# Heads of a latent attention: how the row maxima get into the query tile, and VectorE's order in a round

**Trace summary.** The page is one execution under the profiler, slowest core; times in us unless marked ns, Lnnn a source line. Parts: engine busy times, 40 slices in busy tenths (PEclk is TensorE's granted clock), DMA queues, the critical chain, the costliest instruction groups (busy, mean ns, idle before and its releaser), DMA issues.

```text
span 913.1 us, 19073 instructions
## 1 busy us (share of the span) xinstructions
PE 893.2 (98%) x6877; PEld 819.2 (90%) x6877; DVE 684.3 (75%) x1090; ACT 629.5 (69%) x1097; POOL 487.4 (53%) x330
## 2 busy tenths in 40 slices
PE   8999999999999999999999999999999999999997
PEld 7998888888887899999999999987789999899997
DVE  6457676668546578888888888986978888887754
ACT  5524434575435678888888889886678787887862
POOL 0220000135344897686877868773276667376663
PEclk9999999999999999999999999999999999999999
DMA  8565775777754898656556565556143343224221
GB/s 334 211 240 193 294 276 226 285 274 307 273 190 122 228 314 249 207 185 187 181 180 211 183 187 178 181 189 228 50 139 137 140 164 113 93 94 183 93 93 47
DMA packets 80792, 174.83 MB, mean 191 GB/s; under 512 B 7728, under 2 KB 57680, under 8 KB 78160
## 3 DMA queue, kind: packets, MB, share of 16 engines
q1 hardware_dynamic: 80016, 173.63, 55.1%
q10 hardware_dynamic: 704, 0.23, 0.1%
HBM read 161.51 MB, written 11.53 MB: 190 GB/s over the span
## 4 chain that ended last, share of the span: by engine, by line
PE 84%; DVE 6%; ACT 4%; DMA 3%; issue 2%; SPq 0%; DVEq 0%; POOL 0%; ACTq 0%
PE bank L51 21%; PE bank L53 20%; PE bank L52 20%; PE bank L1427 3%; PE bank L1456 3%; PE bank L1457 3%; PE bank L579 3%; PE bank L1861 2%; PE bank L2148 2%; PE bank L1472 2%; DMA ring<-in_L_xattn_Wq_dram 1%; PE bank L1439 1%; PE bank L337 1%; DVE runmax L2439 1%; PE bank L1107 1%
## 5 line engine op out<-in xcount | busy, mean ns | idle before, releaser
L1038 POOL TENSOR_TENSOR wl<-ring,wh 128x1024 fp32r<-128x1024 f32 x68 | 162.1, 2410 | 0.0
L51 PE MATMUL bank<-act_all,W_all 128*128 128x256 f32 (+1 forms) x512 | 153.6, 300 | 1.4 <-POOL W_all L2389 1.0
L51 PE MATMUL bank<-act_all,wh 128*128 128x256 f32 x512 | 146.0, 285 | 0.8 <-DVE qq L1667 0.8
L52 PE MATMUL bank<-act_all,wh 128*128 128x256 f32 x512 | 144.1, 281 | 0.0
L53 PE MATMUL bank<-act_all,wl 128*128 128x256 f32 x512 | 143.6, 281 | 0.0
L53 PE MATMUL bank<-act_all,W_all 128*128 128x256 f32 (+1 forms) x512 | 143.6, 280 | 0.0
L543 POOL TENSOR_TENSOR xa_WT_l<-ring,xa_WT_h 128x1024 fp32r<-128x1024 f32 x16 | 43.7, 2750 | 172.9 <-ACT xa_WT_h L538 163.1
L2389 POOL TENSOR_TENSOR W_all<-rnd,W_all 128x512 fp32r<-128x512 f32 x72 | 92.3, 1293 | 56.5 <-ACT W_all L2274 51.3
L1674 DVE TENSOR_TENSOR pl<-bank,ph 128x512 f16<-128x512 f32 x128 | 88.1, 688 | 42.2 <-ACT ph L1603 38.0
L1035 POOL CAST wh<-ring 128x1024 fp32r<-128x1024 f32 x68 | 69.2, 1047 | 66.9 <-PE bank L53 64.7
L51 PEld LDWEIGHTS bank<-act_all,W_all 128*128 128x128 f32 x512 | 96.6, 189 | 2.6 <-POOL W_all L2389 1.6
(11 more groups left out here) (279 smaller groups left out, 2605.9 us busy)
## 6 DMA issues: line engine op xcount, KB each, us to landing
ring<-in_ctx_dram SPq DMA_DIRECT2D x16, 2048.0 KB, 7.8
ring<-in_L_attn_Wq_rope_dram SPq DMA_DIRECT2D x32, 1024.0 KB, 6.5
ring<-in_L_ffn_W_dram SPq DMA_DIRECT2D x14, 2048.0 KB, 7.6
panel<-in_L_ffn_W_dram SPq DMA_DIRECT2D x48, 512.0 KB, 4.2
w1p<-in_L_ffn_W_dram SPq DMA_DIRECT2D x16, 512.0 KB, 4.2
ring<-in_L_xattn_Wq_dram SPq DMA_DIRECT2D x2, 2048.0 KB, 11.8
ring<-in_L_xattn_Wk_dram SPq DMA_DIRECT2D x2, 2048.0 KB, 7.8
ring<-in_L_attn_Wo_dram SPq DMA_DIRECT2D x4, 1024.0 KB, 5.6
```

The source lines that it names most:

```text
L51: pe.matmul(out, lh, rh, start=start, stop=False, skip_group_check=True)
L52: pe.matmul(out, lh, rl, start=False, stop=False, skip_group_check=True)
L1038: pool.tensor_tensor(half_of(l, i), half_of(r, i), f32(half_of(h, i)), ALU.subtract).then_inc(w_lo, 1)
```

**Starting point.**

| | before |
|---|---|
| time, median of 3 runs | 914.42 us (914.36 to 915.12) |
| the profiled execution: its own time, its span | 915.0 us, 913.1 us |
| busy share of the span: TensorE matmul, VectorE, ScalarE, GpSimd | 98%, 75%, 69%, 53% |
| granted TensorE clock, mean over the span | 0.998 |
| chain that ended last: TensorE, VectorE, ScalarE, DMA, issue | 84%, 6%, 4%, 3%, 2% |
| busy from 350 to 550 us, inside the heads: TensorE, VectorE, ScalarE, GpSimd | 200.0, 168.7, 172.5, 151.4 us |

**Computes.**

```python
c_q, c_kv = x @ Wq_down, x @ Wkv_down
q_c = (c_q @ Wq_up).reshape(b, s, 128, 8);  k_c = (c_kv @ Wk_up).reshape(b, s, 128, 8)
v_c = (c_kv @ Wv_up).reshape(b, s, 128, 8)
q_r = (x @ Wq_rope).reshape(b, s, 128, 64); k_r = x @ Wk_rope
scores = (einsum("bqhd,bkhd->bhqk", q_c, k_c) + einsum("bqhd,bkd->bhqk", q_r, k_r)) / (8 + 64) ** 0.5
out = einsum("bhqk,bkhd->bqhd", softmax(scores), v_c).reshape(b, s, 1024) @ Wo
```

**Change tried.** The two tiles of maxima become two halves of one tile of 128 columns, the one that held the bias rows `b1`, cleared when the heads begin; the maxima of the two row blocks of a group stand 32 columns apart, and one transpose turns both. ScalarE copies the two results, 128 elements each, side by side into a tile `mrow`, ahead of the fourth exponential of the round instead of behind it; GpSimd spreads `mrow` to the four heads of the query tile, between the high and the low halves of its weight split. VectorE takes the first maximum of a group before the fourth low part of the round in front, stages the outputs before the third low part, and takes the maxima of a `W1` panel behind the second maximum of an even round instead of at the end of an odd one. Two semaphores are merged into one, `bias_ready`, which changes no order; these lines are left out below.

```diff
@@ -94,7 +94,8 @@
         ident = sb(top, "ident", [P, P])
         zero = sb(top, "zero", [P, HALF], F32R)
         bqc, bkc, b2c = (sb(top, n, [P, KT]) for n in ("bqc", "bkc", "b2c"))
-        b1rows = sb(top, "b1rows", [NF, P])
+        rows_of_b1 = sb(top, "rows_of_b1", [P, P])
+        b1rows = rows_of_b1[0:NF, :]
         b1c = sb(top, "b1c", [P, NF])
         stats = sb(top, "stats", [P, QT, 2, 6])
         mv = sb(top, "mv", [P, QT, 2])
...
@@ -979,7 +980,7 @@
             qrope, qmix = ([q[:, i, :, :] for q in qq] for i in range(2))
 
 
-            nmax = [sb(ml, f"nmax{i}", [P, QT, GROUP]) for i in range(2)]
+            nmax = [rows_of_b1[:, 64 * i:64 * (i + 1)].rearrange("p (t h) -> p t h", t=QT) for i in range(2)]
 
             def value_part(kt, half, i):
                 n = NHEADS // 2
@@ -1027,12 +1028,14 @@
             def half_of(tile, half):
                 return tile[:, 4 * half:4 * half + 4, :]
 
-            def split_w(pool, g):
+            def split_w(pool, g, between=None):
 
                 landed(pool, g % 2, USE_ROPE + g // 2)
                 h, l, r = wh[g % 2], wl[g % 2], rope_raw(g % 2)
                 for i in range(2):
                     pool.tensor_copy(half_of(h, i), half_of(r, i)).then_inc(w_hi, 1)
+                if between is not None:
+                    between()
                 for i in range(2):
                     pool.wait_ge(w_hi, g * 2 + i + 1)
                     pool.tensor_tensor(half_of(l, i), half_of(r, i), f32(half_of(h, i)), ALU.subtract).then_inc(w_lo, 1)
@@ -1188,6 +1191,7 @@
             q_ready, q_hi, q_cp, q_lo = sem("q_ready"), sem("q_hi"), sem("q_cp"), sem("q_lo")
             mix_ready = [sem(f"mix_ready{b}") for b in range(QBUF)]
             mx_ready, nm_ready, nt_ready, m_row = sem("mx_ready"), sem("nm_ready"), sem("nt_ready"), sem("m_row")
+            m_small = sem("m_small")
             st_ready, ex_ready, p_hi, p_lo = sem("st_ready"), sem("ex_ready"), sem("p_hi"), sem("p_lo")
             val_mid, val_ready, pv_ready = sem("val_mid"), sem("val_ready"), sem("pv_ready")
             o_staged, o_norm = sem("o_staged"), sem("o_norm")
@@ -1299,6 +1303,7 @@
                 for buffers, p in ((wh, "h"), (wl, "l")):
                     buffers.append(sb(hd, f"w{p}1", [P, KT, GC], F32R))
                 w1p = sb(hd, "w1p", [P, D])
+                mrow = sb(hd, "mrow", [P, T])
                 LATE = IN_Q + NCTX
                 ph, pl = ([sb(hd, f"p{n}{i}", [P, GROUP, QT, T], F16) for i in range(2)] for n in "hl")
                 pv_parts = [sb(hd, "pv_parts", [P, 4, T]), rows_q]
@@ -1434,10 +1439,9 @@
                             return
                         pe.wait_ge(nm_ready, (g + 1) * GROUP)
                         if g:
-                            pe.wait_ge(m_row, g)
-                        for t in range(QT):
-                            last = pe.transpose(bank[2][0:GROUP, t * P:(t + 1) * P], nmax[g % 2][:, t, :], ident[:, :])
-                        last.then_inc(nt_ready, 1)
+                            pe.wait_ge(m_small, g * QT)
+                        both = rows_of_b1[:, 64 * (g % 2):64 * (g % 2) + 32 + GROUP]
+                        pe.transpose(bank[2][0:32 + GROUP, 0:P], both, ident[:, :]).then_inc(nt_ready, 1)
 
                     def scores_k(g, h):
 
@@ -1496,7 +1500,7 @@
                             pe.wait_ge(q_lo, NG * GROUP)
                         elif first == 0:
                             pe.wait_ge(nm_ready, NG * GROUP)
-                            pe.wait_ge(m_row, NG)
+                            pe.wait_ge(m_small, NG * QT)
                         for s in range(first, end):
                             wo_product(s // 2, q, s % 2)
 
@@ -1580,9 +1584,11 @@
                         if not valid(g):
                             return
                         act.wait_ge(nt_ready, g + 1)
-                        act.activation(qmix[g % QBUF][96:100, :, :],
-                                       bank[2][0:GROUP, 0:T].unsqueeze(1).to_broadcast([GROUP, GROUP, T]), ACT.Copy,
-                                       bias=SHIFT / RSQRT).then_inc(m_row, 1)
+                        if g:
+                            act.wait_ge(m_row, g)
+                        for t in range(QT):
+                            act.activation(mrow[96:100, t * P:(t + 1) * P], bank[2][32 * t:32 * t + GROUP, 0:P],
+                                           ACT.Copy, bias=SHIFT / RSQRT).then_inc(m_small, 1)
 
                     def exps(g, h):
 
@@ -1623,14 +1629,11 @@
                             high_wo(4)
                         exps(g, 2)
                         high_p(g, 2)
-                        if g == NG - 2:
-                            max_rows(g + 1)
+                        max_rows(g + 1)
                         exps(g, 3)
                         high_p(g, 3)
                         if g == NG - 2:
                             high_wo(5)
-                        else:
-                            max_rows(g + 1)
                         if g in OT_AT:
                             ot_high(act, OT_AT[g])
                     for k in (6, 7):
@@ -1638,7 +1641,7 @@
                     store_outputs(act, NG - 1)
                     ot_high(act, 3)
                     load_outputs(act, NG - 1, range(2, GROUP))
-                    act.wait_ge(q1_chain, 2)
+                    act.wait_ge(q1_chain, 3)
                     act.wait_ge(w1_first, 16)
                     for j in range(2):
                         scale_w1(act, 0, j)
@@ -1679,9 +1682,11 @@
                         dve.tensor_reduce(am1[:, n:n + 1], w1p[:, :], axis=AX.X, op=ALU.max,
                                           apply_absolute_value=True).then_inc(w1_max, 1)
 
+                    link(dve.memset(rows_of_b1[:, :], 0.0))
                     for g in range(FIRST, NG):
-                        maxima(g + 1, 0)
                         maxima(g + 1, 1)
+                        if g % 2 == 0 and g >= 0 and LATE + g // 2 < NF:
+                            maximum_w1(LATE + g // 2)
                         if g in INVERT_AT:
                             invert_sums(dve, INVERT_AT[g])
                         if g in OT_LOW_AT:
@@ -1694,14 +1699,13 @@
                             ot_low(dve, (4, 5))
                         low_q(g + 2, 0)
                         low_q(g + 2, 1)
-                        low_p(g, 2)
                         if valid(g - 1):
                             stage_outputs(dve, g - 1)
+                        low_p(g, 2)
                         if g == NG - 1:
                             add_parts(dve, LAST - 1)
+                        maxima(g + 2, 0)
                         low_p(g, 3)
-                        if g % 2 == 1 and LATE + (g + 1) // 2 < NF:
-                            maximum_w1(LATE + (g + 1) // 2)
                     stage_outputs(dve, NG - 1)
                     invert_sums(dve, LAST - 1)
                     normalise(dve, LAST - 1)
@@ -1730,13 +1734,29 @@
                                 pool.wait_ge(val_mid, 2 * kt + h + 1)
                                 pool.tensor_tensor(value_part(kt, h, 2), r, value_part(kt, h, 1), ALU.subtract).then_inc(val_ready, 1)
 
+                    def spread_max(g):
+
+                        if not valid(g):
+                            return
+                        pool.wait_ge(m_small, (g + 1) * QT)
+                        pool.wait_ge(w_hi if weights(g + 3) else w_lo, min(g + 4, NW) * 2)
+                        if g == NG - 1:
+                            pool.wait_ge(o_norm, 6)
+                        if g >= QBUF:
+                            pool.wait_ge(st_ready, (g - QBUF + 1) * GROUP)
+                        pool.tensor_copy(qmix[g % QBUF][96:100, :, :],
+                                         mrow[96:100, :].unsqueeze(1).to_broadcast([GROUP, GROUP, T])).then_inc(m_row, 1)
+                        pool.wait_ge(m_row, g + 1)
+
                     for g in range(FIRST, NG):
                         if weights(g + 3):
                             if g + 3 >= 2:
                                 pool.wait_ge(q_ready, (g + 2) * 2)
                             else:
                                 pool.wait_ge(e_ready, 3)
-                            split_w(pool, g + 3)
+                            split_w(pool, g + 3, lambda: spread_max(g))
+                        else:
+                            spread_max(g)
                         if g == FIRST + 1:
                             values()
                         if g in ADD_AT:
```

More of the change, by code:

```diff
@@ L247, in build @@
             wk_hi, wk_dve, wk_pool = sem("wk_hi"), sem("wk_dve"), sem("wk_pool")
-            qbk_ready, b1_ready, a_misc, bk_split = sem("qbk_ready"), sem("b1_ready"), sem("a_misc"), sem("bk_split")
+            bias_ready, a_misc, bk_split = sem("bias_ready"), sem("a_misc"), sem("bk_split")
             YT = KT // 2
@@ L349, in first_turns @@
                         pe.wait_ge(tb_lo, 8)
```

(10 more changed lines are left out.)

**Effect.** Run time went up by 1.0%.

The changed kernel takes 924.86 us, median of 6 runs (920.02 to 925.59), against 914.45 us of the kernel before on the same chips: 1.0104 times as long, 95% interval 1.0081 to 1.0126. The forecast was 911.2 us. The profiled execution took 922.57 us with a span of 920.8 us. Busy shares are 97% TensorE, 75% VectorE, 67% ScalarE and 56% GpSimd; the mean granted TensorE clock was 0.997, and between 0.994 and 0.999 in the six runs, the longest runs having the lowest clock.

A forecast was written before the change was run, and what follows sets the result against it. TensorE, without a gap in the heads, was taken to set each of the 32 rounds of 9.47 us. From 914.4 us, 3.5 was subtracted for the removed transpose and 0.3 added: 911.2 us, range 909.5 to 913.8.

The forecast's parts named there:

- One transpose fewer is worth 0.11 us a round, 3.5 us in all: TensorE, heads: a transpose pair takes 0.38 us, a single one 0.27; the 0.11 saved counts in each of 32 rounds.
- The relay over ScalarE and GpSimd is in time: Middle round: copies end at 455.5, GpSimd's spread near 456.6, 0.5 us before the score product that waits for it.
- The low halves of the weights come 2.2 us later, but in time for their use: GpSimd's weight split in the heads: low halves come 2.2 us later, still some 2 us ahead of their use.
- In the last two rounds a panel maximum in front of a low part costs up to 0.5 us: VectorE, last two rounds: its reordering puts a panel maximum before a low part, up to 0.5 us; elsewhere TensorE isn't delayed.
- The strongest way to be slower: GpSimd's spread takes twice its length, the product waits 0.5 us every round, about 927 us; chance of slower 0.08.

**Why the prediction was wrong.**

The main cause of the 10.4 us: the spread of the maxima became work of GpSimd, and GpSimd's queue was looked at only in the middle rounds. In the first round TensorE waited for the spread, and in the last five the work that the spread pushed back held VectorE up; the profiled execution lost 4.7 and 5.0 us there. With ScalarE spreading the first group alone, the kernel took 918.8 us instead of 924.9; with ScalarE spreading the last six groups too, 916.2, against 914.5 before. The 0.1 us saved on TensorE in each round, 3.5 us in all by the forecast, hardly reached the round (9.48 to 9.47 us).

- **One transpose fewer is worth 0.11 us a round, 3.5 us in all.** The size was right, the step from it to the round was wrong. TensorE's records stood one behind another, and it was taken to set the round by itself. A round in the middle of the heads, from one group's transpose to the next group's, went from 9.48 to 9.47 us: the 0.10 us came back as a wait in front of the next rotary product, whose bank VectorE had not cleared. That bank is the end of a chain from the first score product over ScalarE's two exponentials, their copies and the second high part to VectorE's low part and subtractions, and TensorE's 3.4 us from the rotary product to the next score product close the loop. Taking the three copies of ScalarE out of this loop, by doing the second high part first, brought the round to 9.33 us with one transpose and to 9.43 us with two. That the score product behind the transposes still runs 0.36 us is true; that any change of kind of work does this is not, as the one behind rotary products runs 0.28 us in the kernel before.
- **The relay over ScalarE and GpSimd is in time.** Right for the middle: copies of 0.27 us as estimated, a spread of 1.04 us, ended 0.66 us ahead of the product. Not asked for the first round: there GpSimd had value parts (4.5 us) and two casts (2.0 us) ahead of the spread, which began 4.06 us after its input was ready. TensorE waited 1.8 us, its granted clock was at 1.2 GHz for 3.4 us, and the first round took 13.7 us instead of 8.9; 1.2 us of that was a wait for a transfer of keys, which comes and goes: a run in which ScalarE spread the first group had one of 1.3 us as well. The forecast had no term for this.
- **The low halves of the weights come 2.2 us later, but in time for their use.** True for TensorE, which never waited for them. What was missed is whom they meet: in four of the last six rounds VectorE subtracts two operands that both lie in SBUF, and this now starts as GpSimd's second subtraction starts. It took 2.1 to 2.6 us instead of 1.0 to 1.5, ahead of a low part that TensorE waits for, and the five rounds from group 26 to group 31 lost 5.0 us. With the spread on ScalarE for these groups the subtraction took 0.41 us in three of the four rounds and 0.71 in one, and 3.2 us of the 5.0 came back; the rest is put down to ScalarE's longer copies, which delay its own exponentials there, and was not taken apart further.
- **In the last two rounds a panel maximum in front of a low part costs up to 0.5 us.** The loss was ten times as large, 5.0 us over the last five rounds, and the place of this maximum had no part in it. With ScalarE spreading the first group in both, the kernel took 918.79 us with the panel maxima back at the end of the odd rounds and 918.82 with them where the change puts them.
- **The strongest way to be slower: VectorE's traffic doubles the spread.** The spread kept 1.04 us. The two engines did meet, but VectorE was the one held up, by GpSimd's weight subtraction and not by the spread itself.

The sum by the trace: 4.7 + 5.0 - 0.5 = 9.2 us from the first group's transpose to the last, and 0.7 us that the profiled execution of the changed kernel was late before that; 2.3 us of this it won back behind the heads, 0.7 of it by the end of the Wo products and the rest later, where the change has no part. That leaves 7.6 us, the difference of the two profiled spans (920.8 and 913.1) but for rounding. That the median lies 10.4 us up fits the clock: the six executions of the changed kernel had spans of 918.2 to 923.8 us at mean granted clocks of 0.999 to 0.994, and 0.005 of 920 us are 4.6 us (an estimate). When only the first group's spread was taken back, the clock was 0.996 to 1.000 in ten executions and they lay within 3.1 us. How much of the spread between executions is the first round's clock in each of them was not traced.

**What to carry to other kernels.**

An engine without a gap in its records may still be paced by a loop over other engines; compare two rounds instruction by instruction, aligned at one event, before crediting work taken from it. Work moved to a quiet engine has to be costed in the first and the last rounds too, where its queue holds other things. When one engine's work shifts by a few microseconds, ask also which instructions of other engines it will now run beside.

**What the runs showed of the hardware.**

A VectorE subtraction with both operands in SBUF hardly advanced beside a GpSimd subtraction: 256 elements took 0.41 us alone and 2.12 to 2.63 us beside it, longer the earlier in GpSimd's instruction it began, and always ended 0.3 us after that instruction did. GpSimd's own instruction kept its 2.4 us. VectorE's subtractions with one operand in PSUM (0.69 us) and its maxima (1.21 us) kept their durations beside the same GpSimd work. The Trainium skill, "SBUF — State Buffer", section "Who interferes with whom", states this rule: a VectorE instruction with two SBUF inputs contends with a GpSimd instruction that reads SBUF, and the lock on the port pair they share is exclusive. The trace agrees: 2.61 us beside a GpSimd subtraction of 2.4 us that had just begun.

The granted clock fell after TensorE had waited 1.2 us and, soon after, 1.8 us: it was 0.79 and 0.64 on the mean in the stretches of 3 us from 327 and from 330 us, and 256-column products started every 0.21 us instead of 0.12. The 3.0 us of waits thus cost 4.7 us, 1.7 of it by the clock (an estimate from the two means). In a run in which TensorE waited 1.3 us at the same place, and had no second long wait behind it, the clock stayed at 1.00. The Trainium skill, "TensorE: Matmul & The Clock Gate", Part 1, names two levels of this clock, 1.2 and 2.4 GHz; the two spacings agree with that.
